# More fillers ahead of the first product, fewer behind it, and new orders of the steps, in an audio tower on eight cores

**Profiler page.** How to read it: one execution, slowest core, us unless ns; L and a number is a source line. 1 busy time by engine, 2 the same in 40 slices (tenths; PEclk the granted TensorE clock), 3 DMA queues, 4 the chain that set the end, 5 groups by cost and what they waited for, 6 DMA issues and landing times.

```text
span 53.3 us, 1492 instructions; the slowest of 8 cores (50.6 to 53.3 us)
## 1 busy us (share of the span) xinstructions
PE 45.3 (85%) x572; PEld 34.6 (65%) x572; DVE 35.3 (66%) x140; ACT 31.9 (60%) x94; POOL 15.6 (29%) x27
## 2 busy tenths in 40 slices
PE   4999259999996799959999999999999999964600
PEld 2339128786895489739987997888697877722100
DVE  1006030337045309999999999999999987799830
ACT  4500043054209988998999999997786697533000
POOL 5936008055890690000000000000039753201400
PEclk9999995579999999999999999999999999999995
DMA  0689999999993100000000000000000000002052
GB/s 0 161 269 59 317 328 334 312 314 320 315 183 118 46 0 0 0 0 0 18 0 6 0 0 0 0 12 0 0 0 12 0 0 0 0 0 98 12 191 93
DMA packets 2930, 4.69 MB, mean 88 GB/s; under 512 B 331, under 2 KB 1004, under 8 KB 2924
## 3 DMA queue, kind: packets, MB, share of 16 engines
q1 hardware_dynamic: 2924, 4.61, 30.7%
HBM read 4.08 MB, written 0.52 MB: 86 GB/s over the span
## 4 chain that ended last, share of the span: by engine, by line
PE 57%; DVE 12%; ACT 11%; DMA 10%; issue 2%; SPq 2%; DVEq 0%
DMA pos<-in_w_pos 10%; PE ps L716 8%; PE ps L688 7%; PE ps L676 7%; PE ps L660 7%; PE ps L745 5%; ACT k L426 5%; PE ps L700 5%; PE ps L640 4%; PE ps L655 4%; PE ps L718 3%; PE ps L729 3%; DVE y L610 3%; DVE qf L592 2%; DVE xiT L604 2%
## 5 line engine op out<-in xcount | busy, mean ns | idle before, releaser
L354 POOL TENSOR_TENSOR h2b<-h,bias_rows 128x256 f32<-128x256 f32 x4 | 3.0, 750 | 24.9 <-DVE h L574 21.4
L676 PE MATMUL ps<-hnT,wqk 128*128 128x128 f32 x64 | 8.0, 277 | 0.0
L676 PEld LDWEIGHTS ps<-hnT,wqk 128*128 128x128 f32 x64 | 7.6, 192 | 0.3 <-issue 0.2
L426 ACT ACTIVATE k<-ps,bk_par,cst 128x128 f32<-128x128 f32 x16 | 6.5, 467 | 0.0
L534 DVE MAX8 top<-s 128x8 f32<-128x63 f32 x48 | 6.5, 208 | 0.0
L716 PE MATMUL ps<-cst,z 128*128 128x128 f32 x32 | 6.1, 285 | 0.0
L514 DVE BATCH_NORM_STATS2 st<-ps 128x6 f32<-128x256 f32 x4 | 1.7, 426 | 6.1 <-PE ps L660 6.1
L660 PE MATMUL ps<-wtok,xsT 128*128 128x256 f32 x16 | 5.7, 469 | 0.0
L718 PE MATMUL ps<-minus_big,cut 128*128 128x128 bf16 x32 | 5.7, 219 | 0.0
L273 POOL TENSOR_TENSOR X<-X 128x256 f32<-128x256 f32 x5 | 3.6, 725 | 6.6 <-DMA X<-in_x 6.6
L716 PEld LDWEIGHTS ps<-cst,z 128*128 128x128 f32 x32 | 4.5, 140 | 0.9 <-issue 0.2
(11 more groups left out here) (70 smaller groups left out, 88.3 us busy)
## 6 DMA issues: line engine op xcount, KB each, us to landing
X<-in_x SPq DMA_DIRECT2D x8, 256.0 KB, 6.0
wqk<-in_w_qk SPq DMA_DIRECT2D x2, 256.0 KB, 6.2
out<-y SPq DMA_DIRECT2D x4, 128.0 KB, 1.7
wtok<-in_w_tok SPq DMA_DIRECT2D x1, 256.0 KB, 5.4
wv<-in_w_v SPq DMA_DIRECT2D x1, 256.0 KB, 7.5
wo<-in_w_out SPq DMA_DIRECT2D x1, 256.0 KB, 8.7
tern_i<-in_w_ffn SPq DMA_DIRECT2D x1, 256.0 KB, 8.8
bias_rows<-in_b_rows SPq DMA_DIRECT2D x1, 256.0 KB, 8.9
```

Source lines behind the costliest of these rows:

```text
L426: last = nc.scalar.activation(k[:, t, c, :, par, :], qk[:, 1, :].rearrange("p (b n) -> p b n", b=2), ACT.Identity, bias=bk_par[:, c, par:p ...
L676: last = nc.tensor.matmul(chunks_in_psum("qk", t, c)[:, o, :], wqk[:, c, ci, o, :], hnT[:, t, ci, :], start=(ci == 0), stop=(ci == CH - 1))
```

**Starting point.**

- time, median of 3 runs: 54.73 us (54.44 to 54.89)
- time of the profiled execution: 55.07 us
- its span, slowest core (core 4): 53.3 us
- spans of cores 0 to 7: 51.6, 51.8, 53.2, 51.9, 53.3, 50.9, 51.2, 50.6 us
- mean granted clock of cores 0 to 7: 0.971, 0.982, 0.965, 0.994, 0.958, 0.999, 0.978, 0.986
- busy on core 4: PE 45.3, PEld 34.6, VectorE 35.3, ScalarE 31.9, GpSimd 15.6 us

**Task.**

```python
x_tok = x.reshape(B, Mb, 4, D).sum(2) / counts              # 250 frames -> 63 tokens of 256 channels
h = concat([x_tok, fourier(pos)]) @ W.T + b
q, k, v = split(layernorm(h) @ w_qkv + b_qkv)               # 16 heads of 16
scores = q @ k.T * scale                                     # 63 x 63 per head
attn = softmax(scores where among the 6 largest of the row, else -1e9)
h = h + (attn @ v) @ w_out + b_out
n = layernorm(h)
x_int = clip(round(n / act_scale), -127, 127)
h = h + (x_int * act_scale) @ (ternary_weight - 1).T + bias
```

**Modification.** FILL goes from (22, 18, 4, 6) to (30, 8, 4, 6). The lists of ScalarE, VectorE and TensorE are rewritten; GpSimd's list stays. No step is added or dropped. Two constants are set on GpSimd at the start, and ScalarE waits for four of its memsets instead of three. Two new step functions are defined and used by no list.

```diff
--- before.py
+++ after.py
@@ -31,7 +31,7 @@
 WARM_UP = (8,)
-FILL = (22, 18, 4, 6)
+FILL = (30, 8, 4, 6)
@@ -61,25 +61,25 @@
         frames:0 frames:1 frames:2 frames:3 frames:31 tern:0 hb:0 h2b:0 hb:1 hb:2 hb:3 h2b:1 h2b:2 h2b:3
     """,
     "act": """
-        lv1:0 rs1:0 h:0 lsc:0 hnT:0 lv1:1 rs1:1 qk:0 qk:01 h:1 hnT:1 s:0 s:01 lv1:2 rs1:2 qk:1 qk:11 hnT:2
-        h:2 s:1 etop:0 lv1:3 s:11 rs1:3 qk:2 ln:0 h:3 qk:21 etop:1 v:0 hnT:3 s:2 pT:0 s:21 ln:1 pT:01 qk:3
-        qk:31 etop:2 v:1 v:2 oT:0 ln:2 pT:1 pT:11 v:3 etop:3 ln:3 oT:1 pT:2 pT:21 oT:2 lv2:0 rq:0 pT:3 pT:31
+        lv1:0 rs1:0 hnT:0 lv1:1 rs1:1 h:0 qk:0 qk:01 hnT:1 h:1 s:0 lv1:2 s:01 rs1:2 qk:1 qk:11 h:2 hnT:2
+        lsc:0 lv1:3 etop:0 rs1:3 s:1 s:11 ln:0 qk:2 hnT:3 qk:21 v:0 etop:1 h:3 s:2 qk:3 s:21 ln:1 qk:31 pT:0
+        pT:01 v:1 etop:2 v:2 oT:0 pT:1 ln:2 pT:11 etop:3 oT:1 ln:3 v:3 pT:2 pT:21 lv2:0 rq:0 oT:2 pT:3 pT:31
         lv2:1 rq:1 oT:3 lv2:2 rq:2 lv2:3 rq:3 h2:3
     """,
     "dve": """
-        frames:01 scl:0 st1:0 mv1:0 hn:0 frames:11 st1:1 mv1:1 hn:1 frames:21 st1:2 mv1:2 max:0 hn:2 max:01
-        st1:3 ztop:0 mv1:3 cut:0 max:1 den:0 hn:3 max:11 shift:0 ztop:1 z:0 den:1 z:01 cut:1 max:2 max:21
-        shift:1 ztop:2 z:1 z:11 den:2 cut:2 max:3 max:31 shift:2 ztop:3 z:2 den:3 z:21 h2:0 shift:3 cut:3
-        st2:0 z:3 z:31 mv2:0 h2:1 st2:1 mv2:1 qf:0 xi:0 h2:2 qf:1 st2:2 mv2:2 xi:1 xiT:0 qf:2 st2:3 xi:2
-        mv2:3 y:0 xiT:1 qf:3 xi:3 xiT:2 y:1 xiT:3 y:2 y:3
+        frames:01 st1:0 mv1:0 frames:11 hn:0 st1:1 mv1:1 hn:1 frames:21 scl:0 st1:2 mv1:2 max:0 hn:2 max:01
+        st1:3 ztop:0 mv1:3 cut:0 hn:3 den:0 max:1 max:11 shift:0 ztop:1 cut:1 z:0 den:1 z:01 max:2 shift:1
+        max:21 z:1 ztop:2 cut:2 z:11 den:2 max:3 max:31 shift:2 ztop:3 z:2 den:3 z:21 h2:0 shift:3 cut:3
+        st2:0 z:3 mv2:0 z:31 h2:1 qf:0 st2:1 xi:0 mv2:1 h2:2 st2:2 mv2:2 xiT:0 qf:1 qf:2 xi:1 xi:2 st2:3
+        mv2:3 xiT:1 y:0 qf:3 xiT:2 xi:3 y:1 xiT:3 y:2 y:3
     """,
     "pe": """
-        warm:0@6 fill:0@6 tokp:0@7 tok:0@7 tok:01@7 fill:1@6 tokp:1@3 tokp:2@0 tokp:3@2 tok:1@3 fill:2@6
-        hnT:0@5 fill:3@6 tok:11@3 qk:0@1 qk:01@4 hnT:1@1<qk:0 tok:2@0 s:0@4 tok:21@0 qk:1@3 qk:11@7<s:0
-        tok:3@2 tok:31@2 hnT:2@1 s:1@3 qk:2@7 qk:21@1 v:0@0<tok:2 v:1@7<qk:2 hnT:3@6 s:2@1 pT:0@5
-        pT:01@0<v:0 qk:3@6 qk:31@4<s:2 v:2@1 pv:0@0 s:3@2 pT:1@7<v:1 pT:11@1<v:2 v:3@6 proj:0@1<pT:11 pv:1@7
-        pT:2@0 pT:21@6 proj:1@1<proj:0 pv:2@0 pT:3@6 pT:31@2 proj:2@0 pv:3@6 res:3@5 xiT:0@4 proj:3@5
-        xiT:1@2 ff:0@6 xiT:2@7 ff:1@2 xiT:3@6 ff:2@4 ff:3@1
+        warm:0@6 fill:0@6 tokp:0@1 tokp:1@7 tok:0@1 tok:01@1 fill:1@6 tokp:2@2 tokp:3@0 tok:1@7 fill:2@6
+        tok:11@7 hnT:0@5 fill:3@6 qk:0@3 qk:01@6 hnT:1@1<tok:0 tok:2@2 tok:21@2 s:0@3 qk:1@1 qk:11@7<tok:1
+        tok:3@0 tok:31@0 hnT:2@1<qk:1 s:1@3 qk:2@1 qk:21@2 hnT:3@5<s:1 v:0@7 qk:3@6 s:2@2 v:1@1
+        qk:31@0<tok:3 pT:0@7 pT:01@3<s:2 v:2@2 s:3@3<pT:01 pv:0@0 pT:1@7 pT:11@2<v:2 proj:0@1 pv:1@7 v:3@0
+        pT:2@7<pv:1 pT:21@2 proj:1@1<proj:0 pv:2@0 pT:3@7 pT:31@2 proj:2@1<proj:1 pv:3@6 xiT:0@2
+        res:3@1<proj:2 proj:3@1 ff:0@2 xiT:1@4 xiT:2@3 ff:1@2<ff:0 xiT:3@6 ff:2@3 ff:3@4
     """,
 }
 
...
+        minus_least = sb("minus_least", [P, 1])
+        minus_act_max = sb("minus_act_max", [P, P], BF16)
...
+            nc.gpsimd.memset(minus_least[:, :], ACT_MAX - ROUND).then_inc(small_done, 1)
+            nc.gpsimd.memset(minus_act_max[:, :], -ACT_MAX).then_inc(small_done, 1)
...
-            act.wait_ge(small_done, 3)
+            act.wait_ge(small_done, 4)
...
```

More of the change, by code:

```diff
@@ L281, in audio_tower @@
         copied = sorted({t for name, t, _, _, _ in order(ORDERS["act"]) if name == "s"})
+        raised = {t for name, t, _, _, _ in order(ORDERS["pe"]) if name == "ffc"}
         summed = {t for name, t, _, _, _ in order(ORDERS["pe"]) if name == "res"}
@@ L483, in integers, with integers_up @@
                     .then_inc(xiT_done[t], 1)
-            steps = {"h": tokens, "h2": attended, "qfa": scaled, "xia": integers, "lv1": log_variance_1, "rs1": rstd_1, "hnT": copy_hnT, "qk": bias_qk, "v": copy_v, "s": copy_s,
+            def integers_up(t, i):
+                act.wait_ge(xiT_ps, t + 1)
+                nc.scalar.activation(xiT[:, t, :, :], chunks_in_psum("xiT", t), ACT.Relu, bias=minus_least[:, :])\
+                    .then_inc(xiT_done[t], 1)
+            steps = {"xic": integers_up, "h": tokens, "h2": attended, "qfa": scaled, "xia": integers, "lv1": log_variance_1, "rs1": rstd_1, "hnT": copy_hnT, "qk": bias_qk, "v": copy_v, "s": copy_s,
                      "etop": exp_top, "ln": log_den, "pT": exp_pT, "oT": copy_oT, "lsc": log_scale,
@@ L753, in transpose_xi, with feed_forward_shift @@
                 last.then_inc(xiT_ps, 1)
+            def feed_forward_shift(t, i):
+                until(small_done, 5)
+                until(ternT_done, 1)
+                for c in range(CH):
+                    nc.tensor.matmul(in_psum("ff", t)[:, 0:D], minus_act_max[:, :], ternT[:, c, :], start=(c == 0), stop=False)
             def feed_forward(t, i):
@@ L760, in feed_forward @@
                     last = nc.tensor.matmul(in_psum("ff", t)[:, 0:D], xiT[:, t, c, :], ternT[:, c, :],
-                                            start=(c == 0), stop=(c == CH - 1))
+                                            start=(c == 0 and t not in raised), stop=(c == CH - 1))
                 last.then_inc(ff_ps, 1)
@@ L765, in _ @@
                      "qk": queries_keys, "v": values, "s": scores, "pT": transpose_z, "pv": weigh_v, "proj": project,
-                     "xiT": transpose_xi, "ff": feed_forward}
+                     "xiT": transpose_xi, "ffc": feed_forward_shift, "ff": feed_forward}
             for name, t, i, _, before in order(ORDERS["pe"]):
```

**Estimate beforehand.** The first 15 us were taken as bound by TensorE's program order and, on the cores setting the time, by the clock. 54.7 - 1.5 - 0.7 = 52.5 us, set at 52.8 us for a possible remaining fall; range 51.8 to 54.2 us.

**Outcome.** Run time went down by 3.1%.

The changed kernel took 53.1 us (median of 4 executions, 52.73 to 53.29) against 54.81 us before (54.44 to 55.03), a ratio of 0.9686 with a 95% interval of 0.9611 to 0.9762. The profiled execution took 52.73 us, its slowest core 50.9 us (core 2), where the kernel before had 55.07 and 53.3 us. The eight spans were 50.7, 50.6, 50.9, 50.0, 50.8, 50.6, 50.0 and 50.8 us: the two cores that stood out before, with 53.2 and 53.3 us, have no counterpart.

The account below looks back on a forecast made before the run.

Parts of the forecast that it names:

- eight more fillers: Where TensorE idled ahead of the first position product: about 0.5 us of fillers, idle time shrinks to about 1.0 us, clock mostly holds.
- the two terms, 1.5 and 0.7 us: First 15 us: 1.5 us from the clock no longer falling, 0.7 us from fewer fillers behind the token product and order together.
- the sum of 52.5 us: Whole kernel: 54.7 us less 1.5 and 0.7 us, before allowing for a clock that still falls on one core.
- Its other case: The clock still falls on one core, only the second term remains, time near 53.8 us; chance one in three.
- 0.7 us removed: Behind the token product: ten fillers taken out, 0.7 us at full clock.
- 0.6 to 0.9 us kept together with the orders: Fillers and order together gain 0.6 to 0.9 us, carried through the densely filled middle, with the second tile's statistics earlier.
- the normalisation could bear a delay: First normalisation: its delay is affordable, as the normalised tile was ready at 12.16 us and its transpose began only at 13.84.
- 0.5 + 0.3: First normalisation delayed about 0.5 us by the moved position product, some 0.3 us more by the second tile's frame sum.
- The way to end slower: Thinner filling leaves frame waits at 9 to 13 us, clock falls, new middle order adds a ScalarE-VectorE wait: about 55.6 us.

**Why the prediction was right, and which terms were mis-sized.**

**The main cause of the gain is the number of fillers, not the order of the steps.** With the filler counts alone changed, and the old lists, the kernel took 53.2 us against 54.9 us; with the whole change 53.1 us. About 1.1 us of it comes from executions in which no core's clock falls to half any more, and 0.6 us from the ten fillers taken out ahead of waiting work. The part of the gain that hangs on the clock shows only in the median: in its executions without a fall the kernel before took 53.52 to 53.74 us, about 0.5 us more than the changed one.

**Fillers ahead of the first product keep the clock.** The prediction put TensorE's idle time ahead of the first position product and the half clock after it together, and expected eight more fillers to hold the clock on most cores. That is shown. With 30 fillers ahead, in four different kernels, 1 of 128 cores fell, in 1 of 16 executions; with 22 ahead, in three kernels, it was 32 of 200 cores, in 20 of 25 executions, and kernels of both kinds were timed beside each other on the same chip. Where in the span a core fell is known from the traced executions alone: there, with 22 ahead, four of 24 cores fell, all at 7.8 to 8.5 us. With 6 ahead the kernel took 57.25 us, and all eight traced cores ran at half clock in this part, four after a fall and four because their clock had not risen yet. With only these eight fillers added the kernel took 53.81 us instead of 54.9 us, while in the middle of the cores whose clock held every moment stayed the same to 0.01 us. With only these eight taken back out of the changed kernel it took 55.86 us. They work through the clock alone, since TensorE had nothing to do there but wait for a load. The Trainium skill, TensorE: Matmul & The Clock Gate, section "What's actually happening", says that the array's clock is halved by default and that activity releases it, and lists two states. The traces agree: every core's recorded clock changes begin with a rise after the start of the warm-up, at 3.4 to 6.8 us with 22 or 30 fillers ahead, and the same four position matmuls take 2.07 us ahead of it or after a fall, and 1.13 us at full clock.

**Its size was overrated.** The prediction read 1.6 us between a core whose clock fell and one whose clock held, which the whole path confirms (43.8 against 42.2 us from the position product to the last output), and entered 1.5 us of it as a gain of the median. The median gave 54.9 - 53.81 = 1.1 us. In 5 of 15 executions of the old kernel no core fell, and these took about 53.6 us; and without a fall the slowest core is one whose loads came late (in the profile before, core 3 with 51.9 us, whose first position product began last, at 7.38 us), not the typical one. So the two terms, 1.5 and 0.7 us, measured 1.1 and 0.6 us, and the sum of 52.5 us was too low. Its other case, in which the clock still falls on a core, was put at 53.8 us, though 54.7 - 0.7 is 54.0. The weight of one in three for that case lifted the forecast to 52.8 us, towards the 53.1 us measured; no core fell in the four executions, so that part of the nearness is luck.

**Ten fillers fewer behind the token product give 0.6 us, all of it kept.** The prediction had 0.7 us removed and 0.6 to 0.9 us kept together with the orders. Taking the ten out moved the first query product from 6.06 to 5.47 us after the position product and the last output from 42.21 to 41.62 us: the same 0.59 us at both ends of a middle that TensorE fills. In time it was 53.81 to 53.2 us.

**The orders give 0.0 to 0.2 us.** The prediction was right that the normalisation could bear a delay, though it read the room on the core whose clock had fallen (1.7 us): on core 0 of the kernel before the normalised tile was ready at 10.39 + 0.55 = 10.94 us and its transpose began at 12.00. The delay was 0.4 us and not 0.5 + 0.3, since the second tile's frame sum fits into VectorE's wait for ScalarE. The new front still costs 0.37 us at the first query product (5.84 against 5.47 us after the position product, with the same fillers), which the prediction did not have. The second tile's statistics did come earlier, 5.09 against 5.67 us after it. The first projection came 1.5 us earlier than with the old lists and the same fillers (26.09 against 27.58 us from the position product). By the last output 0.22 us was left (41.40 against 41.62). Part is given back between the first and the second projection. These two fences are TensorE's projections on core 0 of the changed kernel, and on core 0 with the old lists and the new filler counts, whose first position products began at 6.98 and 7.14 us:

```profile
33.07 1.08 PE L756 MATMUL ps<-wo,oT 128*128 128x256 f32 x4
...
37.11 1.08 PE L756 MATMUL ps<-wo,oT 128*128 128x256 f32 x4
...
40.13 1.08 PE L756 MATMUL ps<-wo,oT 128*128 128x256 f32 x4
```

```profile
34.71 1.13 PE L745 MATMUL ps<-wo,oT 128*128 128x256 f32 x4
...
37.78 1.08 PE L745 MATMUL ps<-wo,oT 128*128 128x256 f32 x4
...
40.79 1.08 PE L745 MATMUL ps<-wo,oT 128*128 128x256 f32 x4
```

Counted from the position product the lead is 34.71 - 7.14 - (33.07 - 6.98) = 1.5 us, then 0.5 and 0.5 us: TensorE does the values of tile 3 (1.09 us) in that interval, which the old list had done earlier. Another 0.2 us is gone by the statistics of the last tile, which start at 43.91 - 6.98 = 36.93 us against 44.38 - 7.14 = 37.24 us: in the new list the scaling and rounding of tiles 1 and 2 stand just ahead of them (no run put these back alone). And at the end three of the eight cores meet a second fall of the clock, where with the old lists and the same fillers one did. The last feed-forward product of the changed kernel, on core 1 and on core 0:

```profile
47.47 0.39 PE L778 MATMUL ps<-ternT,xiT 128*128 128x256 bf16 x2 [0.30 <-DVE xiT L615]
```

```profile
47.39 0.61 PE L778 MATMUL ps<-ternT,xiT 128*128 128x256 bf16 x2 [0.30 <-DVE xiT L615]
...
48.10 0.48 DVE L621 SCALAR_TENSOR_TENSOR y<-ps,scl,h2b 128x256 f32<-128x256 f32 x1 [0.38 <-PE ps L778]
```

On cores 0, 2 and 7 the clock had fallen when this product ran, and the last output was finished at 41.6 to 41.7 us, as late as with the old lists. So on the slowest core of the profiled execution the orders gave nothing that can be seen.

**The way to end slower did not come.** The prediction feared that thinner filling behind the product would let the clock fall between 9 and 13 us. With 8 behind and 30 ahead it held on all 32 cores of the changed kernel. With the new orders and 22 ahead, 8 fillers behind (10 of 48 cores fell, 55.86 us) were no worse than 18 (6 of 32, 56.61 us): what makes this kernel slow is too few fillers ahead. The new order in the middle added no time either: with the clock held and 18 behind, the last output stood at 42.0 us with the new orders and at 42.21 with the old ones.

**Open.** The idle time alone does not decide a fall. Before, cores with 1.30 and 1.56 us of it fell while one with 2.12 us did not, and one core fell at 0.99 us in the changed kernel with 22 ahead. The four cores that fell in traced executions with 22 ahead had first risen to full clock at 4.4 to 5.1 us, and four that held through waits of 1.57 to 2.12 us had risen earlier, at 3.4 to 3.9 us; but one core that rose at 4.55 us and waited 1.11 us held too, and no run tests whether the moment of the rise decides. With 30 ahead, waits of up to 1.37 us held on all 32 traced cores, so it is shown that the eight fillers keep the clock, but not that they do so by making the wait shorter, as the prediction had it. Why falls were longer with the new orders and 22 ahead (spans of 54.4 to 56.8 us on 6 of 16 fallen cores, against 1 of 16, with 57.5 us, in the kernel before) was not settled. One core also fell with 30 ahead, so the fillers make a fall rare, not impossible.

**What to carry to other kernels.**

Where all cores must finish, look at each core's clock and span before adding up engine time: a fall on one or more of eight cores set two thirds of the executions of the kernel before, and matmuls whose results nobody reads, put where TensorE waits for its first load, made it rare (1 of 16 executions) at no cost on the path. The same fillers put where work is waiting behind them cost their full duration, 0.6 us for ten. A step that comes 1.5 us earlier in the middle is worth only what is left of it at the last output, so follow such a lead to the end of the lists before counting it.

**What the runs showed of the hardware.**

The clock column reads 1.00 also where the clock has not risen yet. With 6 fillers ahead, core 0 showed 1.00 in every stretch up to 17 us while its matmuls took 2.07 us instead of 1.13 us, and its first query product came 10.5 us after the position product; the changes kept in its trace begin with a rise at 16.84 us. The same holds for the start of every kernel here: in the kernel before, 22 fillers took 2.51 us on core 5, which first rose at 6.47 us, and 1.46 us on core 3, which rose at 3.48 us, with 1.00 in the column all along. The Trainium skill, TensorE: Matmul & The Clock Gate, section "Seeing it yourself", warns that the trace events of the clock gate were observed to be unreliable. Here the recorded changes agree with the pace of the matmuls where the two were compared, and it is the stretch ahead of the first record that misleads. The duration of a repeated matmul is the safer sign.

A fall differs in cost: 1.6 us at the last output in the old kernel's profile, but spans of 55.5 to 57.5 us, 4 to 6 us above the other cores, in 7 executions of the old and the new lists with 22 fillers ahead or, once, with 30.
